# Graph attention heads on 8 cores: mixed heads summed in a PSUM bank, keys and sums through the bank of the turned probabilities

**Trace summary.** The page is one execution under the profiler, slowest core; times in us unless marked ns, Lnnn a source line. Parts: engine busy times, 40 slices in busy tenths (PEclk is TensorE's granted clock), DMA queues, the critical chain, the costliest instruction groups (busy, mean ns, idle before and its releaser), DMA issues. The chain is left out here.

```text
span 478.5 us, 8019 instructions; the slowest of 8 cores (473.4 to 478.5 us)
## 1 busy us (share of the span) xinstructions
PE 399.6 (84%) x3190; PEld 198.9 (42%) x3190; DVE 376.0 (79%) x513; ACT 280.1 (59%) x433; POOL 90.3 (19%) x55
## 2 busy tenths in 40 slices
PE   4999979866989999898989898977678868877761
PEld 1444544623444545454545354733454422223211
DVE  0005987499998999999999999059565879999974
ACT  1000020447878787787777777526733687899932
POOL 1000000100000010000101010100003368999930
PEclk9999999999999999999999998997999989999996
DMA  7996800120000000000000000000005000000000
GB/s 195 290 149 155 281 6 1 56 121 1 3 0 2 1 1 1 2 2 1 1 1 1 0 4 0 3 0 0 3 0 178 0 1 0 1 0 2 0 0 22
DMA packets 13620, 17.78 MB, mean 37 GB/s; under 512 B 8960, under 2 KB 10240, under 8 KB 13456
## 3 DMA queue, kind: packets, MB, share of 16 engines
q1 hardware_dynamic: 13584, 17.28, 13.2%
HBM read 17.02 MB, written 0.26 MB: 36 GB/s over the span
## 5 line engine op out<-in xcount | busy, mean ns | idle before, releaser
L648 ACT ACTIVATE l_probs<-l_probs,l_neg_max 128x1024 f32<-128x1024 f32 x72 | 83.0, 1153 | 43.9 <-DVE l_neg_max L735 43.9
L723 DVE TENSOR_TENSOR l_scaled_scores<-wide,adj_rows 128x1024 f32<-128x1024 f32 x72 | 87.9, 1221 | 5.2 <-PE wide L472 4.4
L735 DVE CUSTOM_DVE_ANT_0 l_probs<-l_scaled_scores,l_probs 128x1024 f32<-128x1024 f32 x72 | 87.6, 1217 | 0.1
L658 ACT ACTIVATE l_probs_t<-pair 128x512 f32<-128x512 f32 x144 | 77.3, 589 | 9.9 <-PE pair L484 9.5
L472 PE MATMUL wide<-l_keys,l_xt 64*128 64x512 f32 x256 | 70.0, 623 | 0.2 <-DVE l_scaled_scores L723 0.2
L484 PEld LDWEIGHTS pair<-ident,l_probs 64*128 64x128 f32 x1152 | 44.3, 141 | 58.6 <-issue 49.4
L484 PE MATMUL pair<-ident,l_probs 64*128 64x64 f32 x1152 | 51.6, 230 | 18.7 <-ACT l_probs_t L658 13.1
L498 PE MATMUL spare<-l_probs_t,xn 128*64 128x256 f32 x480 | 65.9, 396 | 0.0
L730 DVE TENSOR_SCALAR l_probs<-l_scaled_scores 128x1024 f32<-128x1024 f32 x72 | 54.8, 761 | 2.0 <-PE pair L484 1.9
L498 PEld LDWEIGHTS spare<-l_probs_t,xn 128*64 128x64 f32 x480 | 29.4, 137 | 42.7 <-issue 28.5
L1204 DVE SCALAR_TENSOR_TENSOR adj_rows<-wide,l_agg_f,l_beta 128x1024 f32<-128x1024 f32 x32 | 40.9, 1281 | 4.1 <-PE wide L990 3.9
(11 more groups left out here) (281 smaller groups left out, 544.3 us busy)
## 6 DMA issues: line engine op xcount, KB each, us to landing
adjT<-in_adjT SPq DMA_DIRECT2D x8, 512.0 KB, 9.8
adj_rows<-in_adj SPq DMA_DIRECT2D x8, 512.0 KB, 11.2
adjT_early<-in_adjT SPq DMA_DIRECT2D x1, 2048.0 KB, 7.9
l_adjT_late<-in_adjT SPq DMA_DIRECT2D x1, 2048.0 KB, 8.2
l_w_raw<-in_weight SPq DMA_DIRECT2D x2, 768.0 KB, 18.0
l_whT<-in_WhT SPq DMA_DIRECT2D x2, 256.0 KB, 20.1
l_wh<-in_Wh SPq DMA_DIRECT2D x2, 256.0 KB, 6.4
l_maskT<-in_HT SPq DMA_DIRECT2D x2, 256.0 KB, 4.2
```

What stands on the lines that cost most here:

```text
L648: nc.scalar.activation(a.probs[q % 3][:, :], a.probs[q % 3][:, :], ACT.Exp, bias=a.neg_max[:, col:col + 1], scale=-1.0, accum_out=a.sums[: ...
L658: nc.scalar.activation(a.probs_t[n % 2][:, :, turned_columns(c, t)], half_of(k.pair, t).rearrange("p (m n) -> p m n", n=F), ACT.Copy).then ...
L723: nc.vector.tensor_tensor(by_parity(a.scaled_scores[q % 2][:, :]), by_parity(k.wide[q % 2][:, :]), adj_by_parity(q % NC), ALU.mult).then_i ...
L735: nc.vector.tensor_tensor_reduce(out=a.probs[q % 3][:, :], in0=a.scaled_scores[q % 2][:, :], in1=a.probs[q % 3][:, :], scale=-1.0, scalar= ...
```

**Timings so far.**

| what | value |
|---|---|
| median of three runs | 480.41 us |
| the profiled execution: time / span of its slowest core | 480.55 / 478.5 us |
| TensorE busy, matmuls | 399.6 us, 84% |
| VectorE busy | 376.0 us, 79% |
| ScalarE busy | 280.1 us, 59% |
| GpSimd busy | 90.3 us, 19% |
| stretch 202 to 226 us (heads): TensorE / VectorE / ScalarE / GpSimd busy of 24.00 us | 22.76 / 23.31 / 19.15 / 1.27 us |
| stretch 298 to 318 us (end of the heads): the same, of 20.00 us | 18.57 / 3.06 / 8.98 / 1.28 us |
| stretch 318 to 348 us (output pass): the same, of 30.00 us | 21.29 / 23.91 / 17.72 / 0.00 us |
| granted TensorE clock from 130 to 274 us | 1.00 |

**Reference program.**

```python
def gat_layer(x, graph, W, b):
    h = x @ W
    s = jnp.einsum('bnd,bmd->bnm', h, h) * graph
    s = jnp.where(s == 0.0, NEG_INF, s)
    a = jax.nn.softmax(s, axis=2)
    return jnp.einsum('bnm,bmd->bnd', a, h) + b
heads = jax.vmap(lambda W, b: gat_layer(flow_x, graph, W, b))(Wh, bh)
cat = jnp.moveaxis(heads, 0, 2).reshape(B, N, H * D)
x = jax.nn.leaky_relu(cat, negative_slope=0.01)
out = gat_layer(x, graph, W_out, b_out)
return jax.nn.leaky_relu(out, negative_slope=0.01)
```

**Patch.** The mix of a head leaves the list of slots. TensorE adds the mixed heads of 0 to 6 up in `bank_m` itself (start at head 0, stop at head 6), ScalarE copies the bank once, and GpSimd's additions are gone. The last head's mix goes to `bank_u`. Keys and sums are made in half 0 of `pair`: they wait until the turned probabilities of their step are read, and the next turning waits until ScalarE has read them. After a step with a head product or a slot the values go ahead of the turning, otherwise ahead of the head product. The keys move three steps later. In the output pass the values go two pieces a step, and half of the first last-values product goes a step earlier.

```diff
@@ -406,8 +406,8 @@
             if i >= 1:
-                slots.append((done - 20 if i >= 2 else -1, "keys", i))
-            slots += [(done + (1 if i < heads - 1 else -1), "sums", i)] + [(done + 6, "mix", i)] * (i < heads - 1)
+                slots.append((done - 17 if i >= 2 else -1, "keys", i))
+            slots.append((done + (1 if i < heads - 1 else -1), "sums", i))
         else:
@@ -426,6 +426,7 @@
     head_steps = {} if out else {8 * i + 12: i for i in range(NI - 1)}
+    mix_steps = {} if out else {8 * i + 14: i for i in range(NI - 1)}
     last_step = max([slots[-1][0], *head_steps]) + 1
@@ -435,6 +436,7 @@
     ctx_bank = lambda n: k.bank_m if out and n == 1 else k.wide[0][:, 0:H2] if n == LAST else k.bank_u
+    slot_bank = half_of(k.pair, 0)
     columns_of = lambda p: slice(p * 2 * P, (p + 1) * 2 * P)
@@ -477,6 +479,8 @@
                     pe.wait_ge(leaky_ready, head_steps[q - 1] + 1)
+                for m in () if out else at_step(q - 1):
+                    pe.wait_ge(slot_read, m + 1)
                 if q >= 1:
@@ -500,14 +504,14 @@
-            def weigh_last_values(j):
+            def weigh_last_values(j, blocks=range(NC)):
                 pe.wait_ge(turned_read, 8 * LAST + 4 * j + 4)
-                for block in range(NC):
+                for block in blocks:
                     for t in range(2):
...
                                                 start=block == 0, stop=block == NC - 1)
-                if j == 1:
+                if j == 1 and block == NC - 1:
                     last.then_inc(values_done, 1)
@@ -521,27 +525,30 @@
                 _, kind, i = slots[m]
-                if m >= 1 and not out:
-                    pe.wait_ge(slot_read, m)
-                elif not out:
-                    pe.wait_ge(first_keys_read, 1)
+                if not out and slots[m][0] >= 0:
+                    pe.wait_ge(turned_read, 2 * (slots[m][0] + 1))
                 if kind == "keys":
-                    last = nc.tensor.matmul(k.bank_m, a.gram[:, i, :], a.xt_halves[:, :], start=True, stop=True)
+                    last = nc.tensor.matmul(slot_bank, a.gram[:, i, :], a.xt_halves[:, :], start=True, stop=True)
                 elif kind == "sums":
...
                         for t in range(2):
-                            last = nc.tensor.matmul(k.bank_m[tile_of(t), j * P:(j + 1) * P], a.rinv[:, 2 * j + t:2 * j + t + 1].broadcast_to([P, F]), k.ident[:, :], start=True, stop=True)
-                elif kind == "mix":
-                    pe.wait_ge(leaky_ready, i + 1)
-                    for t in range(2):
-                        last = nc.tensor.matmul(k.bank_m[tile_of(t), :], a.wo[:, i, :], half_of(a.leaky, t), start=True, stop=True)
+                            last = nc.tensor.matmul(slot_bank[tile_of(t), j * P:(j + 1) * P], a.rinv[:, 2 * j + t:2 * j + t + 1].broadcast_to([P, F]), k.ident[:, :], start=True, stop=True)
                 else:
...
                 last.then_inc(slot_done, 1)
+
+            def mix(i):
+
+                pe.wait_ge(leaky_ready, i + 1)
+                pe.wait_ge(first_keys_read, 1)
+                for t in range(2):
+                    last = nc.tensor.matmul(k.bank_m[tile_of(t), :], a.wo[:, i, :], half_of(a.leaky, t), start=i == 0, stop=i == NI - 2)
+                if i == NI - 2:
+                    last.then_inc(first_mixed, 1)
@@ -570,24 +577,35 @@
                 live = 0 <= n < LAST
+                pieces = ((0, 1), (2, 3), (), ())[c] if out and live else (c,) if live else ()
+                before_turning = live and not out and (step - 1 in head_steps or bool(at_step(step - 1)))
+                if before_turning:
+                    for piece in pieces:
+                        weigh_values(n, piece)
                 if step < ST:
...
                         slot(m)
-                if live and c == 3:
-                    weigh_values(n, c)
+                if live and c == 3 and not before_turning:
+                    for piece in pieces:
+                        weigh_values(n, piece)
                 if step + 4 < ST:
                     scores(step + 4)
+                if live and c < 3 and not before_turning:
+                    for piece in pieces:
+                        weigh_values(n, piece)
                 if step in head_steps:
                     head(head_steps[step], step)
-                if live and c < 3:
-                    weigh_values(n, c)
+                if step in mix_steps:
+                    mix(mix_steps[step])
                 for m in at_step(step):
-                    if slots[m][1] in ("sums", "mix", "keys"):
+                    if slots[m][1] in ("sums", "keys"):
                         slot(m)
-                if out and step in (ST - 1, ST):
-                    weigh_last_values(step - ST + 1)
+                if out and step in (ST - 2, ST - 1):
+                    weigh_last_values(0, range(G) if step == ST - 2 else range(G, NC))
+                if out and step == ST:
+                    weigh_last_values(1)
             if out:
@@ -599,6 +617,7 @@
                 pe.wait_ge(turned_read, 2 * ST)
+                pe.wait_ge(slot_read, len(slots))
                 if p == 1:
@@ -608,16 +627,16 @@
                 pe.wait_ge(leaky_ready, NI + p)
-                pe.wait_ge(slot_read, len(slots))
+                pe.wait_ge(ctx_ready, NI)
                 if p == 1:
-                    pe.wait_ge(mixed, NI)
+                    pe.wait_ge(mixed, 1)
                 for t in range(2):
-                    last = nc.tensor.matmul(k.bank_m[tile_of(t), columns_of(p)], a.wo[:, NI - 1, :], half_of(a.leaky, t)[:, columns_of(p)], start=True, stop=True)
+                    last = nc.tensor.matmul(k.bank_u[tile_of(t), columns_of(p)], a.wo[:, NI - 1, :], half_of(a.leaky, t)[:, columns_of(p)], start=True, stop=True)
                 last.then_inc(last_mixed, 1)
...
-                pe.wait_ge(mixed, NI + p)
+                pe.wait_ge(mixed, p + 1)
                 for t in range(2):
@@ -630,14 +649,15 @@
             last_mix(0)
-            keep_busy(nc, k, 1, k.bank_u)
+            pe.wait_ge(first_mixed_read, 1)
+            keep_busy(nc, k, 1, k.bank_m)
             last_head(1)
             turn_h2(0)
-            keep_busy(nc, k, 1, k.bank_u)
+            keep_busy(nc, k, 1, k.bank_m)
             last_mix(1)
-            keep_busy(nc, k, 3, k.bank_u)
+            keep_busy(nc, k, 3, k.bank_m)
             turn_h2(1)
-            keep_busy(nc, k, 2, k.bank_u)
+            keep_busy(nc, k, 2, k.bank_m)
@@ -665,21 +685,17 @@
                 _, kind, i = slots[m]
-                if kind == "fold" or (kind == "mix" and i == NI - 1):
+                if kind == "fold":
                     return
...
                         act.wait_ge(scores_ready, NC * (i - 1))
-                    nc.scalar.activation(a.keys[i % 2][:, :], k.bank_m, ACT.Copy).then_inc(slot_read, 1)
-                elif kind == "sums":
+                    nc.scalar.activation(a.keys[i % 2][:, :], slot_bank, ACT.Copy).then_inc(slot_read, 1)
+                else:
                     if i >= 1:
                         act.wait_ge(ctx_ready, i)
-                    nc.scalar.activation(a.inv[:, :], k.bank_m, ACT.Copy).then_inc(slot_read, 1)
-                else:
-                    if i >= 1:
-                        act.wait_ge(mixed, i)
-                    nc.scalar.activation(a.mix_part[:, :], k.bank_m, ACT.Copy).then_inc(slot_read, 1)
+                    nc.scalar.activation(a.inv[:, :], slot_bank, ACT.Copy).then_inc(slot_read, 1)
@@ -701,6 +717,9 @@
                     exponentials(step + 2)
+                if step in mix_steps and mix_steps[step] == NI - 2:
+                    act.wait_ge(first_mixed, 1)
+                    nc.scalar.activation(a.mix_part[:, :], k.bank_m, ACT.Copy).then_inc(first_mixed_read, 1)
             if out:
@@ -809,8 +828,8 @@
                 dve.wait_ge(last_mixed, p + 1)
-                dve.wait_ge(mixed, NI - 1 + p)
-                nc.vector.tensor_tensor(a.xt_halves[:, columns_of(p)], a.h2t[:, columns_of(p)], k.bank_m[:, columns_of(p)], ALU.add).then_inc(mixed, 1)
+                dve.wait_ge(first_mixed_read, 1)
+                nc.vector.tensor_tensor(a.xt_halves[:, columns_of(p)], a.mix_part[:, columns_of(p)], k.bank_u[:, columns_of(p)], ALU.add).then_inc(mixed, 1)
             dve.wait_ge(h2_turned, 2)
@@ -822,13 +841,6 @@
                 pool.wait_ge(mask_step, 2)
-                for i in range(NI - 1):
-                    pool.wait_ge(slot_read, slot_of["mix", i] + 1)
-                    if i == 0:
-                        nc.gpsimd.tensor_copy(a.h2t[:, :], a.mix_part[:, :]).then_inc(mixed, 1)
-                    else:
-                        pool.wait_ge(mixed, i)
-                        nc.gpsimd.tensor_tensor(a.h2t[:, :], a.h2t[:, :], a.mix_part[:, :], ALU.add).then_inc(mixed, 1)
```

(4 more changed lines are left out.)

**Outcome.** New time over old: 1.0085, so slower.

The changed kernel is slower by just under one per cent: 485.69 us, median of 8 runs (483.76 to 488.04), against 481.64 us of the kernel before in 8 runs (479.25 to 482.95). The ratio is 1.0085 with a 95% interval of 1.0063 to 1.0108, some 4 us. The forecast was 477.0 us, slightly faster.

What follows compares the result with a forecast made beforehand. In the heads VectorE was taken as nearly full, with TensorE close behind. From 480.4 us, 2.4 us for seven heads (about 0.35 each) and 1.0 for the output pass came off: 477.0 us, range 470.5 to 481.5.

Steps and rivals of the forecast that it cites:

- the price of the shared bank: Heads, keys and sums steps: TensorE's waits around ScalarE's reads cost about 0.3 us a head net of filling, mostly at sums.
- The way named for the other side: Heads: two shared-bank reads hold TensorE and scores 0.5 us each beyond the fill, giving 486.4 us; slower by over 1%: 0.12.
- values in TensorE's wait ahead of the head product: Mix step of a head: values fill TensorE's 0.97 us wait, so 0.6 to 0.7 of VectorE's 1.29 us come back.
- GpSimd's hold on VectorE's fill: Mix step: GpSimd's addition stretches the fill from 0.69 to 1.77 us; removing these 1.08 us was not counted as gain.
- about 2.0 us of a head's 25.74 were lost: Heads before the change: 25.74 us each against about 23.75 undisturbed, so about 2.0 us a head lost, some 13 in all.
- The 1 us of the output pass: Output pass: half of the first last-values product, 1.92 us, goes a step earlier, shortening its end by about 1 us.

**Why the prediction was wrong.**

The forecast was 477.0 us, with 470.5 to 481.5 as the range; the changed kernel took 485.69, 0.85% (0.63 to 1.08%) more than the kernel before.

The main cause. Keys and sums, two small products of each head, were moved into the PSUM bank (TensorE's output memory) in which it turns, that is transposes, each step's probabilities. This lengthens the stretch between two turnings on TensorE's list. Either TensorE waits there for ScalarE's read of the keys or sums, or, as the change has it, it weighs a piece of values (a product of the half head before) in that time. Both bring the next turning too late: at the sums it came 4.30 us after the one before, where it had come 3.44 after it in the kernel before, without loss. VectorE's step takes 2.88. VectorE can't fill its next buffer of probabilities until the buffer is turned, so it lost 0.61 us after the sums and 0.68 us more after the keys in nearly every head, together 7.2 us. The gain at the mix, the step with a head's product with W_out, was 3.5 us. With 0.15 us in the first and the last head that is 3.85 us more for the heads, from 197.38 to 201.23 us.

What shows this. With keys and sums in a bank of their own and the values back behind the turning at these two steps, the two losses were gone, the heads took 195.35 us and the kernel 0.49% less than before. With only the bank put back they took 200.68: the piece of values ahead of the turning costs 5.3 us by itself. With only the order put back, values after the turning everywhere, and the bank still shared, they took 208.97, and the kernel 2.25% more than before: without the filling the waits, 0.73 and 0.74 us on TensorE, lie open, and the mix loses its 1.40 again. With the old order in the own bank they took 198.87, so in that order the shared bank costs 10.1 us. The new order takes 7.7 off the 208.97, 3.5 of them at the mix, where it helps in the own bank too; it softens the shared bank's cost, but doesn't undo it. In all kernels with the own bank the mixed heads were not added up (keys and sums overwrite the bank that would hold their sum), so none of them is a finished alternative.

The steps of the prediction, one by one:

- The step that failed is the price of the shared bank, 0.3 us a head net of the filling, mostly at the sums. It was 0.61 at the sums, in six heads, and 0.68 at the keys, in five: 1.29 together in a full head. The prediction asked whether the score products would be late, and took a wait that is filled with work for a wait that is paid. It didn't ask for the turning, which VectorE waits for too: in the kernel before it already waited for one 6 times from 105 to 290 us, 1.9 us in all, and in the changed kernel 17 times (VectorE's waits on core 3 in that stretch: what waited, for what; total us, times, longest):

```profile
DVE l_probs L749 <- PE pair L488: 5.7, 17, 0.7
DVE l_scaled_scores L742 <- PE wide L474: 4.4, 6, 0.7
```

- The way named for the other side, that the two reads hold TensorE and so the scores beyond the filling, was the right place with the wrong mechanism: TensorE wasn't held at the sums, it was at work on the values while the turning fell due. That its 486.4 us lies close to the measured 485.69 is in part luck: it set 7 us of loss against nothing at the mix, where the runs show 7.2 lost and 3.5 won, and took off 1 us for the output pass, which alone brought no time that shows.
- That values in TensorE's wait ahead of the head product give back 0.6 to 0.7 us of the 1.29 at the mix held, with 0.59 just below it. In the own bank, with one piece of values put ahead of the head product and one ahead of the turning behind it, the mix step's loss goes from 1.40 to 0.81 too. It came back in six heads; the sum counted seven.
- That GpSimd's hold on VectorE's fill, 0.69 to 1.77 us, is no gain held. Without GpSimd's additions alone the kernel before took 0.9992 of its time (0.9970 to 1.0014); the fill fell to 0.70 and the wait for the scores behind it rose from 0.21 to 1.29 us. The Trainium skill, "SBUF — State Buffer", section "Who interferes with whom", says that VectorE and GpSimd share a pair of ports, that a VectorE operation such as `tensor_scalar` can use it in a two-port mode, and that whoever issues first then has it for the whole instruction while the other is blocked. The trace agrees on the hold (the fill is a `tensor_scalar`): the addition began at 176.99 and took 1.27 us, and the fill that began at 177.04, 1.22 us before the addition's end, took 1.08 longer. But the hold cost no time here, as the scores that the next step needs came later still.
- That about 2.0 us of a head's 25.74 were lost before the change holds, and it set a bound for gains only: the head takes 26.46 after.
- The 1 us of the output pass was 1.73 in its stage, 34.12 to 32.38 us. It was too small because it counted half of the last-values product, and the last piece of the values left the last step as well. In the changed kernel (timeline):

```profile
348.24 0.71 PE L488 MATMUL pair<-ident,l_probs 64*128 64x64 f32 x16 [0.37 <-ACT l_probs_t L678]
348.88 1.09 PE L512 MATMUL spare<-l_probs_t,l_h 128*64 128x128 f32 x16
...
349.90 0.44 PE L541 MATMUL wide<-ident,l_ctx 128*128 128x128 f32 x2
350.28 1.97 PE L512 MATMUL spare<-l_probs_t,l_h 128*64 128x128 f32 x32
```

  The last product starts 2.04 us after the last turning, 3.77 before the change. Made alone in the kernel before, this change brought no time that shows: 0.9995 (0.9968 to 1.0022).
- The end of the heads, from their last scaled scores to the first of the output pass, wasn't in the sum. It grew from 23.7 to 25.4 us, as the median of the cores. On the three cores of each kernel whose TensorE clock was granted in full in this stretch, it took 23.44 before and 23.85 after. These 0.4 us go with the shared bank: with the bank shared and the old order it took 23.84 to 23.87 at the full clock, and with keys and sums in their own bank 23.43 to 23.45. On the other five cores of either kernel the clock fell for a while. Where that left a mean granted clock of 0.93, the stretch took 23.66 to 23.85 us before and 25.33 to 25.52 after. Here is that place on the slowest core (timeline, and a window whose third number from the end is the granted clock):

```profile
301.65 0.71 PE L488 MATMUL pair<-ident,l_probs 64*128 64x64 f32 x16 [1.12 <-issue]
...
303.63 1.12 PE L488 MATMUL pair<-ident,l_probs 64*128 64x64 f32 x16 [1.27 <-ACT l_probs_t L678]
...
304.68 1.97 PE L502 MATMUL spare<-l_probs_t,xn 128*64 128x256 f32 x8
```

```profile
303.60:306.00 2.40, 2.37 (x22) 1.73 (x24) 0.20 (x1) 2.10 (x4) 0.00 (x0) 0.50 0.03 7
```

  TensorE stood 1.12 and 1.27 us, then had the lower of its two clock levels, 1.2 GHz, and a piece of values took 1.97 us in place of 1.08. Before the change the clock fell on this core too, but just ahead of a wait for ScalarE that hid most of it, and the stretch took 23.82. In the own bank a mean clock of 0.93 also went with 24.74 to 25.08 us where values stood ahead of a turning, and with 23.74 to 23.84 where none did. So this loss goes with the order and not with the bank alone; why it does, and how much of it is the change's doing, stays open.

Added up: +3.85 in the heads, +0.4 to +1.7 in their end, -1.73 in the output pass make +2.5 to +3.8 us; measured were some 4 (3.0 to 5.2).

**What to carry to other kernels.**

Before sharing a buffer to save a copy, write down what stands between two uses of it on the producer's list, and compare that with the step of the engine that bounds the loop and the slack that its buffers leave (here turnings 3.44 and 3.77 us apart cost nothing at a step of 2.88, and 4.25 and more did): filling a wait with useful work keeps the producer busy, but not the consumer served. Check every product that the bounding engine waits for, not only the nearest one; here the scores were looked at and the turning was not. And an instruction that is visibly stretched is worth its stretch only if no other input of the next step arrives later; add the stretch and the wait behind it, and look for a place where the stretch is missing.

**What the runs showed of the hardware.**

A wait on VectorE cost more than its idle time in the trace: with 0.31 to 0.33 us of idle before the fill (the instruction that fills the masked places), the step grew by 0.61 to 0.68 us, as the next instruction came 0.82 to 0.84 us after the fill's start and not 0.60, and the fill lost its overlap with the one before. The distance of two like instructions shows this, the list of waits does not. The Trainium skill, "Perfetto Trace Analysis", section "Optimization Strategy", says that the same gap repeating on the engine that should be full can mean too few buffers. The trace shows such a gap: the same 0.32 us before the fill came back head after head, and each time the fill waited for the turning of its buffer. Whether a fourth buffer of probabilities beside the kernel's three would take it away was not tried.
